# Eight more warm-up products between the first turn of the rows and the first key product

### What does this kernel compute?

```python
for layer in (0, 1):
    n = layernorm(x)
    q, k, v = n @ Wq, ctx @ Wk, ctx @ Wv         # 16 heads of 8
    q, k = rope(q), rope(k)
    s = q @ k.T / sqrt(8)                        # layer 1: only the 65 latest keys
    x = x + softmax(s) @ v @ Wo
    n = layernorm(x)
    x = x + (moe(n) if layer == 0 else bitlinear_ffn(n))
# moe: 8 experts of width 256, top 2 weighted; bitlinear_ffn: ternary weights, 8-bit rows, GELU
```

### What was edited?

Between the first turn and the first key product TensorE runs eight more of the same warm-up products. They write the bank of the first key product, before it does, and nobody reads them. Nothing else differs.

```diff
-            keep_warm(10, "xn", 0); turn_xn(0); project_k(0); project_q(0); keep_warm(6, "xn", 2); project_k(1)
+            keep_warm(10, "xn", 0); turn_xn(0); keep_warm(8, "k", 0); project_k(0); project_q(0); keep_warm(6, "xn", 2); project_k(1)
             scores(0); keep_warm(3, "xn", 2); turn_xn(1); project_k(2); keep_warm(1, "xn", 2); turn_xn(2)
```

### What does the profiler show before the change?

The page is one execution under the profiler, slowest core; times in us unless marked ns, Lnnn a source line. Parts: engine busy times, 40 slices in busy tenths (PEclk is TensorE's granted clock), DMA queues, the critical chain, the costliest instruction groups (busy, mean ns, idle before and its releaser), DMA issues.

```text
span 110.7 us, 2904 instructions; the slowest of 8 cores (107.6 to 110.7 us)
## 1 busy us (share of the span) xinstructions
PE 99.0 (89%) x1095; PEld 70.0 (63%) x1096; DVE 72.0 (65%) x245; ACT 59.9 (54%) x149; POOL 51.2 (46%) x101
## 2 busy tenths in 40 slices
PE   6829999498999999999999999999979989798771
PEld 2226495166776889889999895686345548443440
DVE  5405599785875152618754758998983526999871
ACT  5004052638179756355265681362196387598970
POOL 8600377500915055695944446940899103462000
PEclk9985999999999999999999999999999999999998
DMA  1999999510000000000000000000000000000012
GB/s 49 166 308 302 323 322 270 143 40 3 6 0 0 6 3 3 0 0 6 0 0 0 0 0 6 0 3 0 6 0 6 0 6 0 0 3 0 0 29 72
DMA packets 2462, 5.75 MB, mean 52 GB/s; under 512 B 272, under 2 KB 1424, under 8 KB 2192
## 3 DMA queue, kind: packets, MB, share of 16 engines
q1 hardware_dynamic: 1872, 3.07, 9.7%
q10 hardware_dynamic: 576, 2.50, 8.1%
HBM read 5.30 MB, written 0.26 MB: 50 GB/s over the span
## 4 chain that ended last, share of the span: by engine, by line
PE 50%; DVE 20%; issue 9%; POOL 8%; DMA 6%; ACT 4%; SPq 0%; DVEq 0%; POOLq 0%; ACTq 0%
PE PS L869 12%; PE PS L884 11%; DVE nmax L1235 6%; DMA pack_b<-in_pack_b 6%; PE PS L721 4%; PE PS L780 4%; PE PS L753 3%; POOL Qmasked L492 3%; PE PS L654 2%; PE PS L671 2%; PE PS L608 2%; ACT P L1044 2%; DVE absmax L1421 2%; POOL fw1q L539 1%; PE PS L855 1%
## 5 line engine op out<-in xcount | busy, mean ns | idle before, releaser
L1235 DVE TENSOR_REDUCE nmax<-PS 128x8 f32<-128x1024 f32 x16 | 19.1, 1218 | 3.9 <-PE PS L721 3.8
L1085 ACT ACTIVATE hid<-PS,pack_f 128x128 f32<-128x128 f32 (+1 forms) x48 | 16.4, 402 | 8.7 <-PE PS L869 8.4
L1044 ACT ACTIVATE P<-PS 128x1024 f32<-128x1024 f32 x16 | 15.9, 1027 | 5.4 <-PE PS L761 5.4
L462 POOL TENSOR_SCALAR var_eps<-moments 128x1 f32<-128x1 f32 x16 | 3.6, 227 | 29.9 <-DVE moments L1175 29.8
L869 PE MATMUL PS<-xgT,pack_g 128*128 128x128 f32 (+1 forms) x96 | 16.7, 312 | 0.0
L884 PE MATMUL PS<-pack_h,hid 128*128 128x128 f32 x128 | 16.7, 276 | 0.0
L884 PEld LDWEIGHTS PS<-pack_h,hid 128*128 128x128 f32 x128 | 15.6, 192 | 0.2
L869 PEld LDWEIGHTS PS<-xgT,pack_g 128*128 128x128 f32 x96 | 13.8, 191 | 0.8
L721 PE MATMUL PS<-Kmasked,Q 32*128 32x512 f32 x64 | 9.1, 639 | 1.9 <-DVE nmax L1235 1.5
L471 POOL TENSOR_TENSOR rstd<-var_eps,minus_half 128x1 f32<-128x1 f32 x16 | 9.0, 569 | 0.6
L753 PE MATMUL PS<-Qmasked,K 32*128 32x512 f32 x64 | 9.0, 632 | 0.1
(11 more groups left out here) (175 smaller groups left out, 193.8 us busy)
## 6 DMA issues: line engine op xcount, KB each, us to landing
pack_h<-in_pack_h ACTq DMA_DIRECT2D x1, 1024.0 KB, 11.2
pack_g<-in_pack_g SPq DMA_DIRECT2D x1, 1024.0 KB, 17.2
pack_j<-in_pack_j ACTq DMA_DIRECT2D x1, 834.5 KB, 17.1
pack_i<-in_pack_i SPq DMA_DIRECT2D x1, 512.0 KB, 17.3
pack_b<-in_pack_b SPq DMA_DIRECT2D x1, 320.0 KB, 6.5
pack_e<-in_pack_e ACTq DMA_DIRECT2D x1, 320.0 KB, 7.6
pack_c<-in_pack_c ACTq DMA_DIRECT2D x1, 260.0 KB, 5.3
fb<-in_fb SPq DMA_DIRECT2D x1, 256.0 KB, 17.6
```

The lines of the kernel that those rows point to most:

```text
L1044: act.activation(P[u % 4][:, 8 * p:8 * p + 8, :], bank("turned", u, p).rearrange("p (h q) -> p h q", h=8), ACT.Exp).then_inc(exp_ready, 1)
L1085: act.activation(hid[expert(g, e) % HID_BUFFERS][:, c, 0:n, :], bank("hid", g, e)[:, c * n * 128:(c + 1) * n * 128].rearrange("p (b q) -> ...
L1235: dve.tensor_reduce(nmax[:, u, 8 * p:8 * p + 8], bank("max", u, p).rearrange("p (h k) -> p h k", h=8), AX.X, ALU.max, negate=True).then_in ...
```

### How long did it take before?

| | us |
|---|---|
| time, median of 3 runs (lowest to highest) | 113.1 (112.32 to 114.04) |
| profiled execution: span of the slowest core (core 6) | 110.7 |
| spans of the eight cores in it | 107.6 to 110.7 |
| TensorE busy on core 6 | 99.0 (89%) |
| VectorE busy on core 6 | 72.0 (65%) |
| ScalarE busy, GpSimd busy on core 6 | 59.9 (54%), 51.2 (46%) |
| pack_b on core 6, from issue to landing | 6.5 |

### What was predicted before the run?

The slowest core, core 6, sets the end, with TensorE waiting for pack_b: 7.7 + 101.5 = 109.2 us instead of 110.7, 1.5 us less. Taking 1.3 us off gave 111.8 us, range 110.7 to 112.9.

### Did it help?

The edit saved 1.0% of the run time.

| | before | after |
|---|---|---|
| time, median (lowest to highest) | 113.48 us (112.32 to 114.04), 4 runs | 111.61 us (111.53 to 111.88), 4 runs |
| ratio after/before | | 0.9895, 95% interval 0.9854 to 0.9936 |
| slowest core in the profiled execution | 110.7 us | 109.3 us |
| spread of the eight cores in it | 107.6 to 110.7 us | 108.3 to 109.3 us |

The kernel is faster by 1.1% by the ratio, which is taken over fast runs alone, and by 1.6% by the medians, which are taken over all four. The times of the changed kernel lie within 0.35 us of each other where those of before lay within 1.7 us. The fastest core did not get faster (107.6 us before, 108.3 us after): the cores that had ended late did.

A forecast was written before the change was run, and what follows sets the result against it.

The forecast's parts named there:

- The lower clock costs 1.58 us, and all of it reaches the end: Key product through six warm-up products: 4.03 us on core 6, 2.45 on core 7; the 1.58 us difference stays to the end.
- Eight products take 1.7 to 1.95 us and fit into the wait: On core 6 the added products fill 5.57 to about 7.4 us, inside the wait for pack_b, and delay nothing.
- The early core is pushed back by 1.3 us, to 108.9 us, and doesn't matter: On core 7, the fastest, the products end near 7.4 us and delay its key product by 1.3 us, harmlessly.
- The slowest core ends at 109.2 us: Core 6 starts its key product at 7.7 us and needs 101.5 us more, so it falls from 110.7 us.
- The time falls by 1.3 us, from 113.1 to 111.8 us: Of 1.5 us saved on the slowest core, 1.3 us was taken, allowing for later loads or a falling clock.
- The clock holds, where before it fell: In core 6's wait before the first key product, the products keep TensorE active, so the clock was expected to hold.
- The way to slower (products at the lower clock that save nothing, 114.4 us): The eight products take 3.4 us, end near 9.0 us and delay core 6 by 1.3 us; over 2% slower had chance 0.03.

### Why was the prediction right, and the step that was too narrow?

The main cause: the added products keep TensorE active in its wait for the first key weights, so the work behind the wait runs at full clock (2.4 GHz) on all eight cores, where on five of them it ran at the lower level (1.2 GHz) before. From the start of the first key product to the end of the six warm-up products behind it, five of eight cores took 3.85 to 4.13 us before and none more than 2.45 us after; the slowest span fell from 110.7 to 109.3 us and the time from 113.48 to 111.61 us (ratio 0.9895, 0.9854 to 0.9936). With TensorE held empty for the same stretch by a ScalarE copy, so that the key product started no later (6.80 to 7.85 us against 6.86 to 8.22 us) with no products before it, the kernel took 113.86 us, where the changed kernel took 111.86 us on the same chip. On the five cores that were at full clock in spite of that hold, the time from the key product to the end was 101.6 to 101.7 us, as with the products: what cost time was the lower clock, and not the copy. Without products in the wait 16 of 32 profiled cores ran all or most of the work behind it at the lower clock, with four, eight or sixteen products there none of 32.

Point by point:

- *The lower clock costs 1.58 us, and all of it reaches the end.* Right on most cores, while on core 6 itself 1.0 us of it did (103.0 to 102.0 us). The time from the key product to the end was 102.9 to 103.2 us on the five cores at the lower clock before, and 101.4 to 101.8 us after on seven of eight. With sixteen products it was 101.4 to 101.5 us on all eight cores although they started 1.2 to 2.5 us later than with eight: nothing behind this point takes a delay in.
- *Eight products take 1.7 to 1.95 us and fit into the wait.* Right on core 6 (5.54 to 7.26 us, 1.72 us). Where TensorE is still at the lower clock when they begin, the estimate is too low: they took 1.99 us on core 3 (5.82 to 7.81), 2.06 us on core 7, and 2.19 us on one core of a later execution.
- *The early core is pushed back by 1.3 us, to 108.9 us, and doesn't matter.* Right: 1.4 us (6.08 to 7.50), 109.0 us. The products make the early cores later and the cores at the lower clock faster; only the second counts, since the slowest core is timed.
- *The slowest core ends at 109.2 us.* Measured 109.3 us, and this close by luck, since two errors offset each other. On core 6 pack_b landed about 0.5 us earlier in this execution (key product at 7.26, not 7.70 us); and its saving ran 0.5 us into the next load, pack_d, which had been hidden: 102.0 us to the end instead of 101.5.
- *The time falls by 1.3 us, from 113.1 to 111.8 us.* It came to 111.61 us. How far it fell depends on the runs of before: 1.2 us by the ratio, 1.9 us by the medians (113.48 to 111.61). The forecast stood on one execution, whose slowest core ended at 110.7 us; in other executions of the kernel before the slowest core ended at 110.2 to 112.2 us, in those of the changed kernel at 109.3 to 109.8 us.
- *The clock holds, where before it fell.* This names half of what happens. Core 6 and core 1 turned the first rows at full clock (0.30 us) and lost it at the end of a wait of 2.1 us or, on core 1, about 0.3 us behind it. Cores 0, 3 and 4 were another case: they turned the rows at the lower clock (0.42 to 0.45 us) and were still at it in the key product, after waits of 0.8 to 1.2 us. There the products don't hold the clock; it rises while they run. Of the 15 profiled cores without products in the wait that turned the rows in 0.41 us or more, 6 ran all or most of the work behind it at the lower clock; of 12 with products, none. Core 0 before:

```profile
5.22 0.42 PE L619 MATMUL PS<-pack_a,xn 128*128 128x128 f32 x1
6.42 1.22 PE L654 MATMUL PS<-pack_b 128*128 128x128 f32 x4 [0.78 <-DMA pack_b<-in_pack_b]
7.44 1.06 PE L671 MATMUL PS<-xnT,pack_c 128*128 128x128 f32 x4
8.29 2.26 PE L608 MATMUL PS<-warm 128*128 128x512 bf16 x6
```

- The same second case is the worst one that was seen: held empty by ScalarE, core 0 turned the rows at the lower clock (0.45 us), took 4.64 us for the stretch that takes 2.35, and ended at 112.1 us. With products in place of the hold no core ended later than 109.8 us in any of the eight timed executions of the changed kernel, which is also why its times spread so little (111.53 to 112.01 us over both chips).
- *The way to slower (products at the lower clock that save nothing, 114.4 us)* did not come. Moving the same eight products behind the wait did cost what they take: 114.60 us, ratio 1.0149 (1.0084 to 1.0214), at least 1.6 us more to the end on every core.

The Trainium skill, page "TensorE: Matmul & The Clock Gate", section "HAM oscillation — how this bites in real kernels", tells of matmuls that start at the lower clock because TensorE waited for a DMA before them. By that, the traces agree: on core 6 the stretch from the key product to the end of the six warm-up products took 4.03 us behind an empty wait and 2.36 us behind a filled one. The kernel there waits about 3 to 5 us each time; here waits of 2.1 us and less went before the lower clock.

What stays open is which waits cost the clock. Before, one core that waited 0.78 us was at the lower clock behind it and one that waited 0.80 us was not; with four products a core waited 1.69 us and kept the full clock, and with fourteen products behind the wait one waited 1.78 us and lost it. Held for the same 1.51 us by ScalarE, two cores were at the lower clock behind it and four at full clock. The length of the wait alone doesn't tell, and nor do the runs show what in TensorE's activity does. Nor is it shown which of four or eight products is better: 111.63 against 111.61 and 111.86 us.

### What carries over to other kernels?

When TensorE waits for a load near the start and the work behind it lies on the path, dummy products in the wait can keep or bring the clock up: here 1.7 us of products in a wait of up to 2.1 us took about 1.6 us off the work behind it, on the cores that had been at the lower clock. They need not fill the wait: four products did as well as eight (111.63 us), though on one core they ended 1.69 us before the load. Past the landing each one adds its full time (sixteen products: 113.26 us, no gain left), and behind the wait they only cost. In a kernel on many cores look at all of them, because such a change may slow some cores (three of eight here) and still shorten the time, which is the slowest core's.

### What was unexpected of the hardware?

- The granted clock of the profile's rows did not show every stretch at the lower clock. On core 0 before, the stretch below took 1.22 us for a key product that takes 0.61 to 0.71 us at full clock, and yet reads 1.00:

```profile
6.40:8.40 2.00, 1.98 (x9) 1.92 (x10) 0.68 (x2) 0.00 (x0) 0.00 (x0) 1.00 0.98 316
```

  The first ten warm-up products read 1.00 as well and took 4.45 us, where eight at full clock took 1.89 us. In these traces the rows show the clock where it fell after it had risen, not where it had not yet risen; the slowest core of the run with the ScalarE hold has a mean clock of 1.000. The duration of a known instruction shows the lower clock in both cases: the turn takes 0.30 us at full clock and 0.42 to 0.45 us below it. The Trainium skill, page "TensorE: Matmul & The Clock Gate", section "Seeing it yourself", warns that the recorded clock events are not fully to be trusted; by that warning, the trace agrees, 1.00 beside doubled durations.
- The clock can fall after the wait is over. With TensorE held empty by GpSimd, core 5 waited 0.92 us before the turn and 0.87 us behind it, and then ran the key and the query product at full clock; only 1.0 us after the wait had ended did the granted clock go to 0.50, and the six warm-up products took 2.74 us in place of 1.46:

```profile
7.31 0.68 PE L656 MATMUL PS<-pack_b 128*128 128x128 f32 x4 [0.87 <-DMA pack_b<-in_pack_b]
7.83 0.63 PE L673 MATMUL PS<-xnT,pack_c 128*128 128x128 f32 x4
8.28 2.74 PE L610 MATMUL PS<-warm 128*128 128x512 bf16 x6
```

- With a GpSimd memset of 1300 columns started beside it, VectorE's normalising of 128 columns took 1.28 us in place of 0.34 us, on all eight cores. That hold, meant to cost nothing, delayed the turn by 0.5 to 1.3 us.
